# Score scales spread by DMA, inputs stored by partition, and LayerNorm in halves in an attention and feed-forward kernel

## The chip, the cores and the metric

The kernel runs on 8 NeuronCores of one Trainium2 chip. Each core has five engines that run side by side: TensorE (PE), VectorE (DVE), ScalarE (ACT), GpSimd (POOL) and SyncE (SP), which here does nothing but issue DMAs, in order. The cores do not talk to each other. The metric is the device time in microseconds of the slowest core.

## What is computed

For x of shape 4 x 512 x 256 the reference adds to x an attention block and a feed-forward block, both fed with the same layer-normalised x:

```python
xn = _layernorm(x, axis=-1)
x = x + _L0_attn_ref(xn, ...) + _L0_ffn_ref(xn, ...)

# attention: 32 query heads, 4 key/value heads, head size 128
q = (xn @ Wq); k = (xn @ Wk); v = (xn @ Wv)
q = _rms_norm(q, q_norm_w); k = _rms_norm(k, k_norm_w)      # per head
q, k = _apply_rope(q, k, cos, sin)
scores = einsum('bhqd,bhkd->bhqk', q, k) * HD ** (-0.5)     # causal, softmax
out = einsum('bhqk,bhkd->bhqd', attn, v) @ Wo

# feed-forward: operands rounded to fp8 e4m3, hidden size 1024
activations = gelu(qdot(xn, w_gating[0])) * qdot(xn, w_gating[1])
outputs = qdot(activations, w_linear)
```

The norm weights are drawn and are not ones.

## The kernel before

Two cores share a batch row of 512 tokens, and each takes 64 query rows (R0) of each of the NB = 4 blocks of 128 tokens, 256 rows in all, against all 512 keys. The tokens are ordered so that a core's own rows come first in each block.

The kernel is written by hand, one instruction stream per engine. Each stream has a prologue in a fixed order and then loops over t, `body(t)` for t = 1 to 11 and `late_body(t)` for t = 12 to 16. One t handles one pair of heads, n, in several stages at once: scores of pair t+1 (`scores`, then `masked_min` on DVE, `softmax_exp` on ACT, `inverse` on DVE, `normalise` on POOL), transposes of pair t (`transposes`, `pT_high` on ACT, `pT_low` on DVE), weighted values and output projection of pair t-1. fp32 products are made of three passes over a high and a low part (`three_pass`), so that every operand is split by a copy on ACT (`_high`, into fp32r) and a subtraction on DVE or POOL (`_low`).

Queries are made in 16 steps u: step u = 2q + c projects four heads (group q) of 128 query rows (half c, two blocks of 64 rows). `q_squares(u)` (ACT) puts the four heads' sums of squares in q_sumsq, `q_mean_square(u)` (DVE, L717 to L728) adds an epsilon, `q_power(u)` (POOL, L1229 to L1238) raises it to -1/2. In the body t they stand at step t+4. The scale is not put on q but on the score rows: `masked_min` passes q_scale as the scale, one number per partition. In a score tile the 128 partitions are two heads by 64 rows, while q_sumsq has two blocks of 64 rows by four heads. This reordering over partitions is done by q_mean_square: four instructions of 64 partitions by 2, that read one half of the partitions and write another.

Keys and values are projected in four groups g (`k_proj`, `k_rotate`, `k_scale`, `kt_high`, `kt_low`; `v_proj`, ...). `rope_tables` on POOL multiplies cos and sin by the norm weights, which `norm_weights` on DVE (L652 to L657) scales first. The feed-forward weights come in twelve pieces i; in body t = i + 1 DVE rounds piece i with `wf_exponent`, `wf_magic` and, after POOL's `wf_add`, in the next body `wf_round`.

At the start DVE runs, in this order: ln_statistics, ln_moments, ln_variance, (POOL: ln_power), centre(0), centre(1), norm_weights, x_copy(1), xq_low(0), xq_low(1), k_rotate(0). norm_weights waits for norms_in, the two weight rows, which are broadcast from DRAM to 128 partitions (L293). POOL runs ln_power, wq_low(0, 0), wq_low(0, 1), then both rope_tables. ACT starts with wq_high(0, 0), wq_high(0, 1), x_copy(0).

SP issues all loads in one order (L286 to L313). In its loop, `load_wq(q)` waits for wq_lo_done, `load_wf(i)` for wf_done of piece i - 4, `load_wo(k)` for wo_done:

```python
            for t in range(-1, LAST):
                if t % 2 == 0 and 3 <= t // 2 + 4 < NQ:
                    load_wq(t // 2 + 4)
                if WFR <= t < NWF:
                    load_wf(t)
                if t % 2 == 1 and 2 <= (t + 1) // 2 < NWO:
                    load_wo((t + 1) // 2)
```

## Time and profile before

| | |
|---|---|
| median of 3 runs | 209.06 us (208.68 to 211.0) |
| profiled execution, slowest core (core 5) | 207.4 us |
| the eight cores in it | 202.6 to 207.4 us |
| busy: PE, DVE, ACT, POOL | 175.4, 176.4, 130.3, 132.1 us |
| DMA: moved, mean rate | 14.51 MB, 70 GB/s |

The profiled execution is one run of its own; its span is 1.7 us below the median. Busy time of an engine counts from an instruction's start to its end, including what it waits inside the instruction. SPq marks instructions of SP's queue.

### The profile page before, as it was taken

How to read it: one execution, taken by the hardware profiler on the slowest of the kernel's cores; microseconds unless marked ns; L12 is line 12 of the kernel's file. 1: busy time of each engine (PE TensorE's matmuls, PEld its weight loads, DVE VectorE, ACT ScalarE, POOL GpSimd, SP SyncE). 2: the span in 40 equal slices, each digit the busy share in tenths (PEclk: the TensorE clock that was granted, in tenths of full speed). 3: DMA queues.
4: the chain of work that ended last, by engine and by line, in shares of the span. 5: the costliest groups of instructions: out<-in, count | busy, mean ns of one | idle time of the engine just before them, and what ended most of it. 6: DMA issues, size and time to landing. Idle time of an engine off the chain costs nothing.

```text
span 207.4 us, 3758 instructions; the slowest of 8 cores (202.6 to 207.4 us)
## 1 busy us (share of the span) xinstructions
PE 175.4 (85%) x1013; PEld 148.0 (71%) x1013; DVE 176.4 (85%) x487; ACT 130.3 (63%) x499; POOL 132.1 (64%) x148
## 2 busy tenths in 40 slices
PE   6435999984999979998988799988997779699993
PEld 2235888982887868887876688876987568569872
DVE  3407985779999999999999999998999998998562
ACT  2122866786787758686947396775878456457820
POOL 0146895557977988676979886786577844740300
PEclk9965899999699999999999999999999978969998
DMA  5669983300020033103410401130020001200001
GB/s 141 166 128 229 295 222 116 101 0 3 2 101 2 2 104 135 67 3 101 155 51 3 152 0 51 31 127 25 26 95 9 0 0 32 71 5 0 0 0 51
DMA packets 11731, 14.51 MB, mean 70 GB/s; under 512 B 704, under 2 KB 8384, under 8 KB 11712
## 3 DMA queue, kind: packets, MB, share of 16 engines
q1 hardware_dynamic: 11712, 14.29, 23.3%
q8 instruction: 8, 0.13, 0.3%
q14 instruction: 11, 0.09, 0.1%
HBM read 14.02 MB, written 0.26 MB: 69 GB/s over the span
## 4 chain that ended last, share of the span: by engine, by line
DVE 50%; PE 26%; issue 11%; DMA 6%; ACT 4%; SPq 2%; DVEq 1%; ACTq 0%
DVE probs L755 9%; DVE q_meansq L727 8%; PE bank_y L494 6%; DVE pT_lo L778 6%; DMA norm_w<-in_k_w 6%; DVE wg L795 5%; DVE rope_a L660 4%; DVE rope_b L663 3%; DVE wf_pow L785 3%; PE bank_t L457 2%; DVE q_lo L738 2%; PE bank_o L324 1%; PE bank_o L323 1%; PE bank_o L322 1%; PE bank_q L322 1%
## 5 line engine op out<-in xcount | busy, mean ns | idle before, releaser
L1038 ACT ACTIVATE probs<-probs,exp_bias 128x512 f32<-128x512 f32 (+2 forms) x64 | 36.0, 565 | 27.7 <-DVE exp_bias L755 27.5
L1251 POOL TENSOR_SCALAR probs<-probs,inv_sum 128x512 f32<-128x512 f32 (+3 forms) x60 | 36.3, 612 | 25.3 <-DVE inv_sum L764 25.3
L755 DVE CUSTOM_DVE_ANT_0 probs<-bank_s,maskf,q_scale 128x512 f32<-128x512 f32 (+2 forms) x64 | 33.6, 539 | 5.2 <-PE bank_s L324 4.7
L457 PE MATMUL bank_t<-idf,probs 128*128 128x128 f32 x160 | 27.9, 281 | 10.0 <-POOL probs L1251 8.6
L494 PE MATMUL bank_y<-wo_sb,oT 128*128 128x256 f32 x128 | 32.2, 397 | 1.0 <-ACT oT L1065 1.0
L778 DVE TENSOR_TENSOR pT_lo<-bank_t,pT_hi 128x384 fp32r<-128x384 f32 (+1 forms) x64 | 28.5, 448 | 3.3 <-ACT pT_hi L1052 3.3
L457 PEld LDWEIGHTS bank_t<-idf,probs 128*128 128x128 f32 x160 | 19.4, 143 | 16.4 <-POOL probs L1251 12.2
L494 PEld LDWEIGHTS bank_y<-wo_sb,oT 128*128 128x128 f32 x128 | 24.5, 198 | 5.3 <-issue 1.9
L1244 POOL TENSOR_TENSOR rope_a<-rope_a,rope_b 128x512 f32<-128x512 f32 x16 | 20.6, 1288 | 9.3 <-DVE rope_b L663 9.3
L1052 ACT ACTIVATE pT_hi<-bank_t 128x384 fp32r<-128x384 f32 (+1 forms) x64 | 25.1, 417 | 1.1 <-PE bank_t L457 1.1
L1199 POOL TENSOR_TENSOR wq_lo<-wq_raw,wq_hi 128x512 fp32r<-128x512 f32 x16 | 20.5, 1286 | 6.0 <-ACT wq_hi L959 6.0
L322 PE MATMUL bank_s<-kt_hi,q_hi 128*128 128x512 f32 (+2 forms) x48 | 21.4, 445 | 1.7 <-DVE exp_bias L755 1.7
L727 DVE TENSOR_SCALAR q_meansq<-q_sumsq 64x2 f32<-64x2 f32 x64 | 21.7, 339 | 0.7
L1255 POOL TENSOR_TENSOR wf_raw<-wf_raw,wf_pow 128x512 f32<-128x512 f32 x12 | 16.4, 1363 | 4.7 <-DVE wf_pow L790 4.7
L322 PE MATMUL bank_o<-pT_hi,v_hi 128*128 128x512 f32 (+2 forms) x48 | 17.9, 373 | 0.0
L1238 POOL TENSOR_TENSOR q_scale<-q_meansq,neg_half 128x4 f32<-128x4 f32 x16 | 16.7, 1045 | 0.3 <-DVE q_meansq L727 0.3
L324 PE MATMUL bank_o<-pT_hi,v_lo 128*128 128x512 f32 (+2 forms) x48 | 16.8, 350 | 0.0
L323 PE MATMUL bank_o<-pT_lo,v_hi 128*128 128x512 f32 (+2 forms) x48 | 16.7, 348 | 0.0
L324 PE MATMUL bank_s<-kt_hi,q_lo 128*128 128x512 f32 (+2 forms) x48 | 16.6, 345 | 0.0
L323 PE MATMUL bank_s<-kt_lo,q_hi 128*128 128x512 f32 (+2 forms) x48 | 16.6, 345 | 0.0
L322 PE MATMUL bank_q<-wq_hi,xq_hi 128*128 128x512 f32 x28 | 12.9, 460 | 3.2 <-DVE rope_b L663 2.9
L1015 ACT ACTIVATE q_square<-bank_q 128x128 bf16<-128x128 f32 x56 | 14.5, 275 | 0.8 <-PE bank_q L324 0.8
(130 smaller groups left out, 439.0 us busy)
## 6 DMA issues: line engine op xcount, KB each, us to landing
wq_raw<-in_wq SPq DMA_DIRECT2D x8, 512.0 KB, 3.8
wo_sb<-in_wo SPq DMA_DIRECT2D x8, 512.0 KB, 3.5
wf_raw<-in_w_gating SPq DMA_DIRECT2D x8, 256.0 KB, 7.4
wf_raw<-in_w_linear SPq DMA_DIRECT2D x4, 256.0 KB, 2.8
x_sb<-in_x SPq DMA_DIRECT2D x2, 256.0 KB, 3.1
...
```

Of the source, the lines that this page charges most:

```text
L322: pe.matmul(bank_ap, a_hi, b_hi, start=first, stop=False)
L323: pe.matmul(bank_ap, a_hi, b_lo, start=False, stop=False)
L324: return pe.matmul(bank_ap, a_lo, b_hi, start=False, stop=last)
L457: mm = pe.transpose(bank_t[i % 2][:, to:to + P], probs[:, n % 2, first:first + P], idf[:])
L494: mm = pe.matmul(bank_y[:, c * C:(c + 1) * C], oT[:, n % 2, h, c * P:(c + 1) * P], wo_sb[:, k % 2, (2 * n + h) % WOC], start=(n == 0 and h ...
L727: i = dve.tensor_scalar(q_meansq[h * R0:(h + 1) * R0, u % 2, 2 * a:2 * a + 2], src, RMS_EPS * D, None, ALU.add)
L755: dve.tensor_tensor_reduce(probs[:, r, tri(i)], bank_s[i % 2][:, part_of_bank(i)], maskf[:, S - w:S], scale=q_scale[:, q % 3, i // 2, s:s ...
L778: dve.tensor_tensor(p_blocks(pT_lo, r, i, w), bank_t[i % 2][:, at:at + w * P].rearrange("p (j t) -> p j t", t=P), p_blocks(pT_hi, r, i, w) ...
L1038: act.activation(p, p, ACT.Exp, bias=exp_bias[:, n % 2, i:i + 1], scale=-1.0, accum_out=row_sum[:, n % 2, i:i + 1]).then_inc(exp_done[i], 1)
L1052: act.activation(p_blocks(pT_hi, r, i, w), bank_t[i % 2][:, at:at + w * P].rearrange("p (j t) -> p j t", t=P), ACT.Copy).then_inc(pT_hi_do ...
L1244: pool.tensor_tensor(rope_a[:, u % 2], rope_a[:, u % 2], rope_b[:, u % 2], ALU.add).then_inc(q_added, 1)
L1251: pool.tensor_scalar(p, p, inv_sum[:, n % 2, i:i + 1], 1.0, ALU.mult, ALU.mult).then_inc(probs_ready[i], 1)
```

## The change

Three things change; the three-pass products do not.

1. q_mean_square becomes one instruction over 128 partitions by 4, in the order of q_sumsq (ACT writes the four heads' sums in the order 0, 2, 1, 3). q_power writes to a ring q_rstd of NS = 6 steps. A new function on SP, spread_scales(u), waits for q_pow and (from group 3 on) for min_done of the old readers, and issues four SBUF to SBUF DMAs of 64 partitions by 2 numbers, which do the reordering into q_scale. masked_min waits for their landing, q_scaled, in place of q_pow. In SP's order spread_scales(0) and (1) stand behind load_wq(2), (2), (3) and (4) behind load_wq(3), and spread_scales(t + 4) at the head of each t from 1 on.
2. All inputs are stored by the host with the partition first, so that each DMA reads one run per partition (`wq[:, q]`, `wf[:, i]`, ...). Identity, norm weights (already repeated over 128 rows), cos, sin and mask become one tensor `tables`, loaded in three DMAs: the identity, 6 x 128 columns (weights, cos and sin of the keys; tables_in[0]), 3 x 128 columns (cos and sin of the queries, mask; tables_in[1]). The mask is copied into place by DVE (mask_copy).
3. LayerNorm runs by halves of two token blocks: each half has its own statistics, epsilon and pow. xq_low and x_own are one instruction per half where they were two. The order changes: ACT takes x_copy(0) and x_own(0) ahead of wq_high(0, 0), and x_own(1) ahead of wq_high(0, 1); POOL makes the key tables ahead of wq_low(0, 0) and the query tables behind wq_low(0, 1). wf(2) and wf(3) are loaded behind wo(0), wq(2) ahead of it.

The core of the diff:

```diff
+            def spread_scales(u):
+                if not 0 <= u < NU:
+                    return
+                q, c, k = u // RT, u % RT, u % NS
+                sp.wait_ge(q_pow, u + 1)
+                if q >= 3:
+                    for i in (2 * c, 2 * c + 1):
+                        sp.wait_ge(min_done[i], 2 * (q - 2))
+                for h in range(2):
+                    for a in range(2):
+                        sp.dma_start(q_scale[h * R0:(h + 1) * R0, q % 3, c, 2 * a:2 * a + 2],
+                                     q_rstd[a * R0:(a + 1) * R0, k, 2 * h:2 * h + 2]).then_inc(q_scaled[k], 16)
 
             for j in range(2):
-                sp.dma_start(x_sb[:, 2 * j:2 * j + 2], x_rows[:, 2 * j:2 * j + 2]).then_inc(x_in[j], 16)
-            sp.dma_start(idf[:], ident).then_inc(ident_in, 16)
-            sp.dma_start(wk_sb[:, :, 0:D], wk_rows[:, :, 0:D]).then_inc(wk_in[0], 16)
+                sp.dma_start(x_sb[:, 2 * j:2 * j + 2], x[:, 2 * j:2 * j + 2]).then_inc(x_in[j], 16)
+            sp.dma_start(wk_sb[:, 0], wk[:, 0]).then_inc(wk_in[0], 16)
+            sp.dma_start(idf[:], tables[:, 0:D]).then_inc(ident_in, 16)
+            sp.dma_start(given[:, 0:6 * D], tables[:, D:7 * D]).then_inc(tables_in[0], 16)
             load_wq(0)
-            load_tables(0, cos_k, sin_k, 0, NB)
-            for a, row in ((0, q_w), (1, k_w)):
-                sp.dma_start(norm_w[:, a], row.rearrange("(o d) -> o d", o=1).broadcast_to([P, D])).then_inc(norms_in, 16)
-            load_tables(1, cos_q, sin_q, NB, RT)
-            sp.dma_start(wv_sb[:], wv_rows).then_inc(wv_in, 16)
-            sp.dma_start(wk_sb[:, :, D:W4], wk_rows[:, :, D:W4]).then_inc(wk_in[1], 16)
+            sp.dma_start(given[:, 6 * D:9 * D], tables[:, 7 * D:10 * D]).then_inc(tables_in[1], 16)
+            sp.dma_start(wv_sb[:], wv).then_inc(wv_in, 16)
+            sp.dma_start(wk_sb[:, 1:KV], wk[:, 1:KV]).then_inc(wk_in[1], 16)
             load_wq(1)
-            sp.dma_start(maskf[:, S - P:S], mask).then_inc(mask_in, 16)
-            for i in range(WFR):
+            for i in range(2):
                 load_wf(i)
+            load_wq(2)
+            spread_scales(0)
+            spread_scales(1)
             load_wo(0)
-            load_wq(2)
+            load_wf(2)
+            load_wf(3)
             load_own()
             load_wo(1)
             load_wq(3)
+            spread_scales(2)
+            spread_scales(3)
+            spread_scales(4)
 
             for t in range(-1, LAST):
+                if t >= 1:
+                    spread_scales(t + 4)
                 if t % 2 == 0 and 3 <= t // 2 + 4 < NQ:
                     load_wq(t // 2 + 4)
...
-                for h in range(2):
-                    for a in range(2):
-                        src = q_sumsq[a * R0:(a + 1) * R0, u % 2].rearrange("p (j h) -> p j h", h=2)[:, :, h]
-                        i = dve.tensor_scalar(q_meansq[h * R0:(h + 1) * R0, u % 2, 2 * a:2 * a + 2], src, RMS_EPS * D, None, ALU.add)
-                i.then_inc(q_ms, 1)
+                dve.tensor_scalar(q_meansq[:, u % 2], q_sumsq[:, u % 2], RMS_EPS * D, None, ALU.add).then_inc(q_ms, 1)
...
+            def mask_copy():
+                dve.wait_ge(tables_in[1], 16)
+                dve.tensor_copy(maskf[:, S - P:S], mask_in_tables).then_inc(mask_made, 1)
...
-                dve.wait_ge(q_pow, RT * q + i // 2 + 1)
+                u = RT * q + i // 2
+                dve.wait_ge(q_scaled[u % NS], 64 * (u // NS + 1))
...
-            ln_statistics()
-            ln_moments()
-            ln_variance()
+            ln_moments(0)
+            ln_moments(1)
             centre(0)
             centre(1)
             norm_weights()
+            mask_copy()
             x_copy(1)
...
-            wq_high(0, 0)
-            wq_high(0, 1)
             x_copy(0)
             x_own(0, xq_hi, xq_hi_done)
+            wq_high(0, 0)
             x_own(1, xq_hi, xq_hi_done)
+            wq_high(0, 1)
...
-            ln_power()
+            ln_power(0)
+            ln_power(1)
+            rope_tables(norm_w[:, 0], norm_w[:, 1], ck, sk, key_cos, key_sin, NB)
             wq_low(0, 0)
             wq_low(0, 1)
-            rope_tables(2, 3, ck, sk, 0, NB)
-            rope_tables(0, 4, cq, sq, NB, RT)
+            rope_tables(given_w[0], norm_w[:, 2], cq, sq, query_cos, query_sin, RT)
```

## Rows read from the trace of the kernel before

**Rows 1.** Head of the profile page: span, then busy time by engine
```profile
span 207.4 us, 3758 instructions; the slowest of 8 cores (202.6 to 207.4 us)
...
PE 175.4 (85%) x1013; PEld 148.0 (71%) x1013; DVE 176.4 (85%) x487; ACT 130.3 (63%) x499; POOL 132.1 (64%) x148
```

**Rows 2.** Chain of work that ended last: shares of the span, by line
```profile
DVE probs L755 9%; DVE q_meansq L727 8%; PE bank_y L494 6%; DVE pT_lo L778 6%; DMA norm_w<-in_k_w 6%; DVE wg L795 5%; DVE rope_a L660 4%; DVE rope_b L663 3%; DVE wf_pow L785 3%; PE bank_t L457 2%; DVE q_lo L738 2%; PE bank_o L324 1%; PE bank_o L323 1%; PE bank_o L322 1%; PE bank_q L322 1%
```

**Rows 3.** Windows: stretch, length, busy of PE, PEld, DVE, ACT, POOL, clock, DMA share, GB/s
```profile
2.00:8.00 6.00, 4.20 (x13) 1.44 (x11) 2.86 (x12) 0.00 (x1) 1.03 (x1) 1.00 0.83 219
8.00:12.00 4.00, 1.68 (x11) 1.33 (x12) 0.58 (x2) 2.14 (x5) 1.53 (x2) 0.97 0.29 87
...
20.00:28.00 8.00, 8.00 (x54) 7.30 (x53) 7.47 (x17) 5.97 (x32) 6.81 (x9) 0.88 1.00 289
60.00:140.00 80.00, 72.51 (x419) 61.97 (x418) 79.16 (x232) 57.95 (x237) 64.53 (x70) 1.00 0.22 70
```

**Rows 4.** DMA issues: count, KB of each, median us from issue to landing
```profile
wf_raw<-in_w_linear SPq DMA_DIRECT2D x4, 256.0 KB, 2.8
...
out_x<-y_sb SPq DMA_DIRECT2D x1, 256.0 KB, 2.2
...
norm_w<-in_k_w SPq DMA_DIRECT2D x1, 64.0 KB, 11.8
```

**Rows 5.** Waits: who for whom, us in total, times, longest
```profile
DVE norm_w L656 <- DMA norm_w<-in_k_w: 7.9, 1, 7.9
```

**Rows 6.** Timeline of the first 20 us: start, us, engine, line, what
```profile
7.20 1.38 DVE L635 TENSOR_SCALAR x_sb<-x_sb,mv,ln_rstd 128x256 f32<-128x256 f32 x4 [1.15 <-POOL ln_rstd L1204]
...
10.47 2.49 POOL L1199 TENSOR_TENSOR wq_lo<-wq_raw,wq_hi 128x512 fp32r<-128x512 f32 x2 [3.31 <-ACT wq_hi L959]
...
17.13 1.46 POOL L1217 TENSOR_TENSOR ck<-cos_raw,norm_w 128x256 f32<-128x256 f32 x2 [4.18 <-DVE norm_w L656]
18.55 0.77 POOL L1218 TENSOR_TENSOR sk<-sin_raw,norm_w 128x256 f32<-128x256 f32 x1
...
17.64 2.08 PE L356 MATMUL bank_t<-wk_sb,xT 128*128 128x128 f32 x8 [4.26 <-DVE xT L641]
```

**Rows 7.** Timeline from 28 to 35 us: the first scales and their use
```profile
28.98 1.99 POOL L1238 TENSOR_TENSOR q_scale<-q_meansq,neg_half 128x4 f32<-128x4 f32 x2
...
33.69 0.75 DVE L755 CUSTOM_DVE_ANT_0 probs<-bank_s,maskf,q_scale 128x512 f32<-128x512 f32 x1 [0.93 <-PE bank_s L324]
...
34.48 0.73 ACT L1038 ACTIVATE probs<-probs,exp_bias 128x512 f32<-128x512 f32 x1 [1.98 <-DVE exp_bias L755]
```

**Rows 8.** Windows of q_meansq alone: stretch, length, DVE busy, POOL busy, clock, DMA
```profile
45.00:48.00 3.00, 1.92 (x4) 0.00 (x0) 1.00 0.00 0
...
85.00:87.00 2.00, 0.65 (x4) 0.00 (x0) 1.00 0.06 9
```

**Rows 9.** Timeline from 39 to 42 us, POOL and DVE
```profile
39.90 1.30 POOL L1244 TENSOR_TENSOR rope_a<-rope_a,rope_b 128x512 f32<-128x512 f32 x1 [0.54 <-DVE rope_b L663]
...
39.74 1.67 DVE L727 TENSOR_SCALAR q_meansq<-q_sumsq 64x2 f32<-64x2 f32 x4
```

**Rows 10.** Timeline in the loop: a load, q_power and wf_exponent of two bodies
```profile
79.89 0.37 SPq L260 DMA_DIRECT2D wq_raw<-in_wq  x1
...
96.62 1.02 POOL L1238 TENSOR_TENSOR q_scale<-q_meansq,neg_half 128x4 f32<-128x4 f32 x1
...
100.76 0.71 DVE L785 TENSOR_SCALAR wf_pow<-wf_raw 128x512 uint32<-128x512 uint32 x1
...
106.08 1.18 POOL L1238 TENSOR_TENSOR q_scale<-q_meansq,neg_half 128x4 f32<-128x4 f32 x1
...
111.37 1.38 DVE L785 TENSOR_SCALAR wf_pow<-wf_raw 128x512 uint32<-128x512 uint32 x1
```

**Rows 11.** The load_wq line: time from issue to landing
```profile
DMA to landing us min/median/max: 3.4/3.8/14.7
```

**Rows 12.** Timeline of SP from 14 to 19 us
```profile
14.89 3.87 SPq L276 DMA_DIRECT2D wf_raw<-in_w_gating  x4
```

More of the change, by code:

```diff
@@ L967, in x_own @@
                 act.wait_ge(xT_done[half], 1)
[L968 to L971 removed]
+                act.activation(own_half(dst, half), own_tokens(half), ACT.Copy, saturate=False).then_inc(done, 1)
             def k_copy(g):
@@ L1231, in q_power @@
                     return
-                q, c = u // RT, u % RT
                 pool.wait_ge(q_ms, u + 1)
-                if q >= 3:
-                    for i in (2 * c, 2 * c + 1):
-                        pool.wait_ge(min_done[i], 2 * (q - 2))
-                pool.tensor_tensor(q_scale[:, q % 3, c], q_meansq[:, u % 2], neg_half[:], ALU.pow).then_inc(q_pow, 1)
+                if u >= NS:
+                    pool.wait_ge(q_scaled[u % NS], 64 * (u // NS))
+                pool.tensor_tensor(q_rstd[:, u % NS], q_meansq[:, u % 2], neg_half[:], ALU.pow).then_inc(q_pow, 1)
             def q_add(u):
@@ L1366 @@
         values = dict(shared)
-        values["x"] = x[b][keys]
-        for name, rows, n in (("q", queries, R // P), ("k", keys, NB)):
-            values["cos_" + name] = cos_t[rows].reshape(n, P, D // 2).transpose(1, 0, 2)
-            values["sin_" + name] = sin_t[rows].reshape(n, P, D // 2).transpose(1, 0, 2)
-        values["ident"] = ident
-        values["mask"] = np.concatenate([hidden] * parts, axis=0)
+        values["x"] = x[b][keys].reshape(NB, P, C).transpose(1, 0, 2)
+        turns = [t[rows].reshape(n, P, D // 2).transpose(1, 0, 2).reshape(P, -1)
+                 for rows, n in ((keys, NB), (queries, R // P)) for t in (cos_t, sin_t)]
+        values["tables"] = np.concatenate([ident, *norms, *turns, np.concatenate([hidden] * parts, axis=0)], axis=1)
         in_maps.append({f"in_{k}": np.ascontiguousarray(values[k]) for k in _INS})
```

156 lines of the change are left out of this document (77 added, 79 removed).

## The prediction, made before the changed kernel was run

> **What bounds the kernel now.** I read the views in this order: head of the page, chain, windows, waits, and then the early and the looped stretch in order of time. The profiled execution spans 207.4 us, with VectorE (DVE) and TensorE busy 85% each [rows 1]. The chain puts one DMA beside the instructions, norm_w<-in_k_w, with 6% of the span, and q_meansq L727 with 8% [rows 2]. The windows split the time in two. From 60 to 140 us DVE is busy 79.16 of 80 us and TensorE 72.51, so there DVE sets the pace, and TensorE is only 7.5 us behind over eight bodies. Before 20 us no engine does: the DMAs move 219 GB/s from 2 to 8 us, only 87 GB/s with a DMA share of 0.29 from 8 to 12 us, and 289 GB/s from 20 to 28 us [rows 3]. In the slow stretch the weight rows broadcast from DRAM are under way; the second takes 11.8 us to land [rows 4], and DVE waits 7.9 us for it [rows 5]. Behind that wait, in DVE's order, stands x_copy(1); TensorE waits for it with the second half of k_proj(0), which starts at 17.64 [rows 6], and everything after follows.
>
> **Start: layout, halves, order.** Now x (512 KiB), wk group 0 (128), the identity (64) and the first table part (384) come first: 1088 KiB = 1.11 MB, in DMAs of 128 whole rows, without a broadcast. At the bounds of 219 and 289 GB/s, counted from 2 us, the part lands at 7.1 or 5.8 us; with wq (512) and the second part (192) it is 1.84 MB, 10.4 or 8.4 us [rows 3]. LayerNorm by halves starts centre(0) about 1.2 us before its 7.20 us [rows 6] and ends centre(1) near 7.8: it costs a second pow on POOL (some 1 us, hidden behind DVE's centre(0)). norm_weights then ends near 8.3, mask_copy waits for the second part, and x_copy(1) stands behind both: it ends between 9.5 and 11, I take 10, against 17.6. But that is not what comes through. q_proj(0) needs wq_lo, and POOL now makes the key tables first. These are two L1217, one L1218 and one L1219, 1.46 + 2 x 0.77, less the overlaps 2.9 us; the two wq_low take 2.49 us [rows 6]. From 8.3 us that is 11.2, then 13.7. Before, q_proj(0) started at about 19.4, when the second half of k_proj(0) (2.08 us) had passed. Gain 5.7 us; if the tables come only at 10.4, 3.3; if POOL's port waits vanish, 6.5. xq_low and x_own, two instructions made one, lie beside POOL's 13.7 us. The later wv, wk and wq(1) parts are 3.3 MB in all by 13.4 to 17 us, and are wanted from 17.5 on: nothing.
>
> **Scales by DMA, the first use.** q_power(0) and q_power(1) end at about 29.98 and at 30.97, and masked_min(0,3) started at 33.69 [rows 7]. It now needs eight small DMAs. An undisturbed issue takes 0.37 us [rows 10], 0.41 with the step to the next, so the eighth is issued at 29.98 + 7 x 0.41 = 32.9, and lands 1.3 (the output's 2.2 us less its 0.26 MB at 289 GB/s) to 2.6 us later [rows 3, 4], at 34.2 to 35.5: 0.5 to 1.8 us late; with three waits of SP I take 1.5. ScalarE idled 1.98 us before this exp [rows 7] and is full behind it, so the delay stays. Queued behind these waits on SP are wo(0), wf 2 and 3, own rows, wo(1), wq(3): they are used from 43 us on, at most 1 us late, behind idle ScalarE. Nothing. Also wq(4) now stands behind the scales of step 4: it lands about when wq_high(4,0) wants it.
>
> **One q_meansq for four.** An undisturbed step costs 0.65 us for its four and would cost one quarter of that: 0.5 us less. But a step can cost 1.67 or 1.92 us [rows 8, 9], since one of the four meets a POOL instruction: in step 2 the later ones were issued after POOL had begun its rope_a at 39.90, and the group lasts to 41.41, POOL's rope_a to 41.20 [rows 9]. A single one, the first of its step at 39.74, is through before. I count 1.45 for step 2 and 1.7 for step 3 (both on the chain), 0.4 for step 4 (k_scale waits for POOL's k_add anyway), nothing for 0 and 1 (q_low waits for ScalarE): 3.6 in all. In the loop eight steps give 0.5 each, 4.0; the last three, beside a nearly full TensorE, I take at 1.5 together: 5.5, between 3 (TensorE takes over) and 8.
> The page "SBUF — State Buffer" of the Trainium skill (section "Who interferes with whom") calls the port pair of DVE and GpSimd an exclusive lock, so that the later one blocks for the other's whole instruction. The trace agrees at 39.90 us. If the long ones were instead the price of this write, each step would keep it and the 3.6 would be 1.5.
>
> **Feed loads behind the scales.** This is what the change costs. In SP's loop spread_scales(t+4) stands ahead of load_wq and load_wf(t), and waits for q_power(t+4), which POOL ends late: for t = 4 at 96.62 + 1.02 = 97.64. Then four issues, 1.7 us with waits, then wq(6), then wf(4). Before, wq(6) left at 79.89 and wf(4) behind it [rows 10]. A wq load takes 3.4 us at best [rows 11]; 0.26 MB behind it at 289 GB/s adds 0.9. wf(4) lands at 97.64 + 1.7 + 4.3 = 103.6, and DVE's wf_exponent wants it at 100.76 [rows 10]: 2.9 us late. Queued behind it are the rest of DVE's body, and soon POOL, ScalarE and TensorE. Where no wq goes ahead (t = 8 and 10), the load needs 1.7 + 2.8 (a linear load [rows 4]) = 4.5 us against the same 3.1 us between q_power's end and wf_exponent: 1.4 late. In odd bodies DVE leaves 4.1 us (t = 5: from 107.26 to 111.37 [rows 10]): 0.4 late. Two of the first kind (4, 6), two of the second, four odd: 5.8 + 2.8 + 1.6 = 10.2. Some of it returns: while DVE stands, POOL runs out of work, and wf_exponent and wf_magic (0.71 us and more, with port waits in it) lose about 0.7 us in each even body; and in later bodies q_power ends a little earlier, some 1.4 us together. I take 6, bounds 3.5 and 10. load_wo has a body and more in hand; wq arrives up to 0.7 us late at ScalarE, which has idle time after it: nothing.
>
> **Sum.** -5.7 + 1.5 - 3.6 - 5.5 + 6.0 = -7.3 us on 207.4. The median of the runs is 209.06, 1.7 above the profiled span; I carry that: 201.8 us.
>
> **Rivals.** A, the feed loads are hidden: DVE's wait at wf_exponent sums to under 1 us, as slack in the bodies takes it; then 195.8, with TensorE as the floor. For it: DMA share of only 0.22 in the loop [rows 3]. Against: each time is worked out from a fixed order of SP, and DVE has no idle time to give. B, the start gives half: tables or wq land at the rate of the first 8 us and POOL's order holds q_proj(0) up: 2.5 to 3.5 us instead of 5.7, about 204.5. C, the other side: SP's issues become the bound. Four wf issues took 3.87 us in a full queue [rows 12]. If a small DMA costs SP 0.97 us and not 0.41, a group takes 3.9, not 1.7, and each of the eight feed loads comes 2.2 later: some 7.5 x 2.2 = +16, 218 us. It decides from about 0.65 us per issue on, where the added 1 us on each feed load eats the gain. Against: the loop's queue is empty, issues there take 0.37 [rows 10].
> The skill's page "DMA: Bandwidth & Descriptors" (section "Bandwidth") warns that transfers under 64 KB are descriptor-dominated and gives about 0.68 us of engine time to its smallest. Estimated from that page, a group would hold the queues 2.7 us and delay each feed load by about 1 us: near 209, the border of C. No row of this trace has such a transfer.
>
> **How the numbers follow.** Forecast 0.56, A 0.13, B 0.17, C 0.09 (half of it beyond 1% slower after a milder form), something else 0.05. The range is 196.5 to 207: it leaves out C and the far end of A. About 1% is what a measurement of this kernel can tell from no change. Faster by over 1% (under 207.0): 0.83; within 1%: 0.08; slower: 0.09.
>
> **What would show it.** Right: DVE's wait for norm weights gone, x_copy(1) near 10 us, q_proj(0) near 13.7, no DMA rate dip at 8 to 12 us; q_meansq 16 times with about 3 to 5 us in all; DVE waits for wf_raw of 2 to 3 us in the bodies of wf 4 and 6, about 1 in 8 and 10; masked_min(0,3) waiting for a q_scale DMA. Wrong: no DMA wait in the loop (A); the first table part after 9 us, or ScalarE waiting for wq first (B); issues of q_scale over 0.65 us (C); TensorE busy over 95% in 60 to 140 us, so that the q_meansq gain is lost.

## The result, and the profile after

| | median | ratio to the kernel before, 95% interval |
|---|---|---|
| kernel before (5 runs) | 209.12 us (208.68 to 211.0) | |
| changed kernel (5 runs) | 220.88 us (219.0 to 221.38) | 1.0542 (1.046 to 1.0624) |

The change makes the kernel 5.4% slower. The prediction said 201.8 us, faster; the time lies outside its range. The profiled execution of the changed kernel spans 216.8 us, 4.1 below its median; the comparisons of single terms below are made on spans. It counts as a slow execution, since the four cores of its slowest core's die span 215.2 us in the median at a clock of 0.935 and the other four 211.8 us at 0.950, but the waits on which the account below rests are there on both: DVE's waits for wf_raw sum to 15.3 to 16.8 us on each of the eight cores. First the page of it: head, DMA packets, the chain by line, and part 6 (count, KB of each, median us to landing).

```profile
span 216.8 us, 3773 instructions; the slowest of 8 cores (210.7 to 216.8 us)
...
PE 178.9 (83%) x1013; PEld 150.8 (70%) x1013; DVE 157.9 (73%) x439; ACT 130.6 (60%) x495; POOL 130.8 (60%) x149
...
DMA packets 10884, 14.56 MB, mean 67 GB/s; under 512 B 5744, under 2 KB 6640, under 8 KB 10864
...
DMA wf_raw<-in_wf 11%; SPq L296 9%; DMA wq_raw<-in_wq 6%; POOL wf_raw L1264 5%; POOL q_rstd L1247 4%; POOL probs L1260 3%; DVE wf_pow L798 3%; DVE probs L768 2%; DVE pT_lo L791 2%; PE bank_y L513 2%; DVE wf_pow L803 1%; PE bank_t L476 1%; POOL k_a L1238 1%; ACT probs L1048 1%; POOL k_rstd L1234 1%
...
wf_raw<-in_wf SPq DMA_DIRECT2D x12, 256.0 KB, 3.8
q_scale<-q_rstd SPq DMA_DIRECT2D x64, 0.5 KB, 1.8
```

DVE is busy 157.9 us against 176.4 [rows 1]: the 18.5 us that the change takes off it are really gone. But the chain, which was DVE work before [rows 2], now leads through feed loads (11%), the issues of the scale DMAs on SP (9%, L296) and wq loads (6%). The waits name the same places (who for whom, total, times, longest):

```profile
DVE wf_pow L798 <- DMA wf_raw<-in_wf: 15.7, 7, 3.9
...
ACT wq_hi L971 <- DMA wq_raw<-in_wq: 12.7, 6, 3.8
...
DVE probs L768 <- DMA q_scale<-q_rstd: 4.2, 1, 4.2
...
DVE maskf L752 <- DMA given<-in_tables: 3.2, 1, 3.2
```

The windows have the columns of [rows 3]:

```profile
2.00:8.00 6.00, 3.53 (x12) 1.25 (x10) 2.88 (x12) 0.00 (x1) 1.34 (x2) 1.00 0.92 201
8.00:12.00 4.00, 2.25 (x16) 1.81 (x16) 1.23 (x5) 1.01 (x2) 2.27 (x5) 1.00 0.96 280
...
60.00:140.00 80.00, 71.35 (x400) 61.14 (x398) 68.93 (x195) 55.78 (x230) 59.49 (x65) 0.96 0.21 60
```

The dip at 8 to 12 us is gone (280 GB/s against 87). From 60 to 140 us DVE is busy 68.93 us against 79.16 and TensorE 71.35 against 72.51 [rows 3]: nobody sets the pace there, the engines stand for loads while the DMA share is only 0.21. The transfers are not short of bandwidth; they leave late.

**Where it is late.** The timeline around the load of wf(4) (start, length, engine, line, what; SPq is SP's queue):

```profile
95.71 1.02 POOL L1247 TENSOR_TENSOR q_rstd<-q_meansq,neg_half 128x4 f32<-128x4 f32 x1
...
96.75 2.38 SPq L296 DMA_DIRECT2D q_scale<-q_rstd  x4
99.18 0.58 SPq L266 DMA_DIRECT2D wq_raw<-in_wq  x1
99.81 0.43 SPq L278 DMA_DIRECT2D wf_raw<-in_wf  x1
...
103.82 0.43 DVE L798 TENSOR_SCALAR wf_pow<-wf_raw 128x512 uint32<-128x512 uint32 x1 [3.89 <-DMA wf_raw<-in_wf]
```

q_power(8) ends at 96.73, SP's wait opens, four issues take until 99.13, wq(6) and wf(4) follow, and DVE, ready at 99.93, stands 3.89 us. Six more such waits lie between 114.81 and 183.66 (0.64, 3.21, 1.74, 2.82, 3.16 and 0.20 us): 15.7 in all.

**The account by stages.** The starts of masked_min(2,3) and masked_min(12,3), ten loop bodies apart, in the changed kernel, then in the kernel before:

```profile
58.57 0.74 DVE L768 CUSTOM_DVE_ANT_0 probs<-bank_s,maskf,q_scale 128x512 f32<-128x512 f32 x1
...
162.47 0.75 DVE L768 CUSTOM_DVE_ANT_0 probs<-bank_s,maskf,q_scale 128x512 f32<-128x512 f32 x1 [0.24 <-PE bank_s L343]
```

```profile
57.45 0.74 DVE L755 CUSTOM_DVE_ANT_0 probs<-bank_s,maskf,q_scale 128x512 f32<-128x512 f32 x1
...
155.74 0.73 DVE L755 CUSTOM_DVE_ANT_0 probs<-bank_s,maskf,q_scale 128x512 f32<-128x512 f32 x1
```

Up to the first of them the changed kernel is 1.1 us later, over the ten bodies 5.6 (103.90 against 98.29), behind them 2.7 (54.3 against 51.7 to the end of the span): together the 9.4 us between the spans.

### The profile page after: what moved, and what is told of

Its sections match the earlier page's. It is cut to its first block, busy times and chain, and to the rows that moved or that the text cites. A ratio compares the mean times of both kernels' runs of the same rounds, so it can differ in the third digit from the quotient of the medians.

```text
span 216.8 us, 3773 instructions; the slowest of 8 cores (210.7 to 216.8 us)
## 1 busy us (share of the span) xinstructions
PE 178.9 (83%) x1013; PEld 150.8 (70%) x1013; DVE 157.9 (73%) x439; ACT 130.6 (60%) x495; POOL 130.8 (60%) x149
## 4 chain that ended last, share of the span: by engine, by line
POOL 17%; DMA 17%; DVE 16%; SPq 9%; issue 9%; PE 8%; ACT 6%; DVEq 0%; POOLq 0%; ACTq 0%
DMA wf_raw<-in_wf 11%; SPq L296 9%; DMA wq_raw<-in_wq 6%; POOL wf_raw L1264 5%; POOL q_rstd L1247 4%; POOL probs L1260 3%; DVE wf_pow L798 3%; DVE probs L768 2%; DVE pT_lo L791 2%; PE bank_y L513 2%; DVE wf_pow L803 1%; PE bank_t L476 1%; POOL k_a L1238 1%; ACT probs L1048 1%; POOL k_rstd L1234 1%
## 5 line engine op out<-in xcount | busy, mean ns | idle before, releaser
L1260 POOL TENSOR_SCALAR probs<-probs,inv_sum 128x512 f32<-128x512 f32 (+3 forms) x60 | 35.1, 592 | 19.1 <-DVE inv_sum L777 19.1
L476 PE MATMUL bank_t<-idf,probs 128*128 128x128 f32 x160 | 28.6, 287 | 16.2 <-DVE pT_lo L791 7.5
L791 DVE TENSOR_TENSOR pT_lo<-bank_t,pT_hi 128x384 fp32r<-128x384 f32 (+1 forms) x64 | 28.5, 448 | 4.7 <-ACT pT_hi L1062 4.7
L513 PE MATMUL bank_y<-wo_sb,oT 128*128 128x256 f32 x128 | 30.6, 382 | 1.0 <-ACT oT L1075 1.0
L1264 POOL TENSOR_TENSOR wf_raw<-wf_raw,wf_pow 128x512 f32<-128x512 f32 x12 | 15.9, 1322 | 18.6 <-DVE wf_pow L803 18.6
L513 PEld LDWEIGHTS bank_y<-wo_sb,oT 128*128 128x128 f32 x128 | 23.4, 190 | 4.8 <-issue 1.8
L798 DVE TENSOR_SCALAR wf_pow<-wf_raw 128x512 uint32<-128x512 uint32 x12 | 7.6, 629 | 15.7 <-DMA wf_raw<-in_wf 15.7
L341 PE MATMUL bank_o<-pT_hi,v_hi 128*128 128x512 f32 (+2 forms) x48 | 18.9, 393 | 0.0
L971 ACT ACTIVATE wq_hi<-wq_raw 128x512 fp32r<-128x512 f32 x16 | 10.0, 626 | 12.7 <-DMA wq_raw<-in_wq 12.7
L343 PE MATMUL bank_o<-pT_hi,v_lo 128*128 128x512 f32 (+2 forms) x48 | 17.4, 362 | 0.0
L342 PE MATMUL bank_o<-pT_lo,v_hi 128*128 128x512 f32 (+2 forms) x48 | 17.3, 361 | 0.0
L1247 POOL TENSOR_TENSOR q_rstd<-q_meansq,neg_half 128x4 f32<-128x4 f32 x16 | 16.6, 1038 | 0.0
## 6 DMA issues: line engine op xcount, KB each, us to landing
wv_sb<-in_wv SPq DMA_DIRECT2D x1, 512.0 KB, 10.4
```

The lines of the kernel that those rows point to most:

```text
L341: pe.matmul(bank_ap, a_hi, b_hi, start=first, stop=False)
L342: pe.matmul(bank_ap, a_hi, b_lo, start=False, stop=False)
L343: return pe.matmul(bank_ap, a_lo, b_hi, start=False, stop=last)
L476: mm = pe.transpose(bank_t[i % 2][:, to:to + P], probs[:, n % 2, first:first + P], idf[:])
L513: mm = pe.matmul(bank_y[:, c * C:(c + 1) * C], oT[:, n % 2, h, c * P:(c + 1) * P], wo_sb[:, k % 2, (2 * n + h) % WOC], start=(n == 0 and h ...
L791: dve.tensor_tensor(p_blocks(pT_lo, r, i, w), bank_t[i % 2][:, at:at + w * P].rearrange("p (j t) -> p j t", t=P), p_blocks(pT_hi, r, i, w) ...
```

## The experiments

Ratios are to the kernel before, run on the same chip beside each; intervals are 95%. **Theory**: the loss is SP's order. Whatever stands behind a scale group's wait leaves late, by the wait and by the price of the issues. **Rival**: the small DMAs themselves hurt (they are late for masked_min, or disturb the other transfers), wherever they stand. A third question is what the other two parts, layout and q_meansq, are worth without this.

**Loop: loads first.** In SP's loop the group moves behind the loads of the same t:

```diff
             for t in range(-1, LAST):
-                if t >= 1:
-                    spread_scales(t + 4)
                 if t % 2 == 0 and 3 <= t // 2 + 4 < NQ:
...
                     load_wo((t + 1) // 2)
+                if t >= 1:
+                    spread_scales(t + 4)
```

> The changed kernel with one edit: in SP's loop the loads of a t stand ahead of its group of four scale DMAs, not behind it. Theory 1 (the loss is the feed loads' place behind the scales: DVE waits 15.7 us in all for wf_raw, ScalarE some 5.5 us for wq_raw in the loop): those waits go, DVE's wait for wf_raw is under 1 us, and the time falls from about 221 to 205 to 208 us. Theory 2 (the loss is the scale DMAs themselves, their landing and the traffic they put on the queues): the waits for wf_raw shrink by less than a third and the time stays above 217.

Measured: 203.56 us, ratio 0.9768 (0.9707 to 0.9829). All 64 DMAs are still there, in groups of the same 2.38 us, and their price is gone with the order: no wait for wf_raw is left. The bodies tell how much. From masked_min(6,3) to masked_min(14,3), where all the waits of the changed kernel lie, it takes 95.4 us and this kernel 79.4: 15.9 less, and the waits were 15.7. So a wait of DVE there lengthens its body by its whole length. The wait of masked_min(0,3) for its scales is left (4.2 us).

**All loads first.** As before, and in the prologue too wo(0), wf(2), wf(3), own rows and wo(1) stand ahead of the first two groups, and wq(4) right behind wq(3), ahead of the group of step 2.

```diff
             load_wq(2)
-            spread_scales(0)
-            spread_scales(1)
             load_wo(0)
...
             load_wo(1)
+            spread_scales(0)
+            spread_scales(1)
             load_wq(3)
+            load_wq(4)
             spread_scales(2)
```

> As the run before, and in the prologue too: wo(0), wf(2), wf(3), the own rows and wo(1) ahead of spread_scales(0), and wq(4) ahead of spread_scales(2). Theory 1: ScalarE's wait of 3.8 us for wq(3) goes (2.3 MB no longer go ahead of it after 33 us), some 2 to 3 us less than the run before, 202 to 205. The wait of masked_min(0,3) for its scales (4.2 us) stays. Theory 2: no difference from the run before.

Measured: 198.24 us, ratio 0.9509 (0.9452 to 0.9566): better than expected. In the changed kernel SP stands from 16.2 us to 27.92, and then everything comes at once. Its timeline, with those who wait behind it:

```profile
27.92 5.00 SPq L296 DMA_DIRECT2D q_scale<-q_rstd  x8
32.97 0.58 SPq L272 DMA_DIRECT2D wo_sb<-in_wo  x1
...
37.40 0.43 SPq L266 DMA_DIRECT2D wq_raw<-in_wq  x1
...
34.26 0.75 DVE L768 CUSTOM_DVE_ANT_0 probs<-bank_s,maskf,q_scale 128x512 f32<-128x512 f32 x1 [4.16 <-DMA q_scale<-q_rstd]
...
46.24 0.63 ACT L971 ACTIVATE wq_hi<-wq_raw 128x512 fp32r<-128x512 f32 x1 [3.79 <-DMA wq_raw<-in_wq]
```

wq(3) is issued at 37.40, last behind 1.8 MB, and ScalarE stands 3.79 us for it. With the loads ahead of the groups that wait is gone, and the timeline of this kernel has masked_min(2,3) and masked_min(12,3) at

```profile
54.72 0.74 DVE L769 CUSTOM_DVE_ANT_0 probs<-bank_s,maskf,q_scale 128x512 f32<-128x512 f32 x1
...
146.09 0.75 DVE L769 CUSTOM_DVE_ANT_0 probs<-bank_s,maskf,q_scale 128x512 f32<-128x512 f32 x1
```

that is 3.9 us before the changed kernel at the first, and 91.4 us apart: 6.9 less than the kernel before over ten bodies. This is what one q_meansq for four is worth, but for some 0.4 us: with layout and LayerNorm alone (below) the ten bodies take 97.9 us, where the kernel before takes 98.3. Its window from 60 to 140 us has the columns of [rows 3] and shows two nearly full engines again:

```profile
60.00:140.00 80.00, 76.15 (x450) 65.97 (x449) 78.10 (x210) 60.83 (x244) 66.82 (x73) 1.00 0.24 67
```

**Only the prologue.** The prologue of the kernel above, the loop of the changed one, which keeps the group ahead of its loads:

```diff
             load_wo(1)
+            spread_scales(0)
+            spread_scales(1)
             load_wq(3)
+            load_wq(4)
...
             for t in range(-1, LAST):
                 if t >= 1:
                     spread_scales(t + 4)
```

> The changed kernel with the prologue's loads alone ahead of the scales (and wq(4) ahead of spread_scales(2)), the loop as in the change. Theory 1 (two separate losses, the prologue's wq(3) of some 5 us and the loop's feed waits of 16): 214 to 216.5 us, with the wait of ScalarE for wq(3) gone and all of DVE's waits for wf_raw left. Rival (both are one queue effect): little change, 219 or more, or the loop's waits shrink too.

Measured: 218.16 us, ratio 1.045 (1.0369 to 1.0531): a smaller gain than expected, and its interval overlaps that of the changed kernel. The early stretch gains as it should (masked_min(2,3) at 54.32, 4.2 earlier), but the end does not follow. DVE's waits for wf_raw stay (15.3 us). A window of the late part, this kernel first, then the changed one, shows a second thing (the clock is the last column but two):

```profile
115.00:180.00 65.00, 59.10 (x308) 50.87 (x307) 50.58 (x143) 41.72 (x148) 39.37 (x46) 0.80 0.20 57
```

```profile
115.00:180.00 65.00, 53.87 (x305) 45.35 (x304) 50.34 (x136) 40.33 (x148) 40.41 (x47) 0.93 0.17 47
```

A mean of 0.80 says that TensorE ran a good part of this stretch at 1.2 and not at 2.4 GHz, after stops of up to 5.1 us in DVE's order; nearly the same number of matmuls keeps it busy 5.2 us longer. In the kernel with all loads first the clock from 60 to 140 us was 1.00. So part of the loss may come back through the clock. The cores of this one execution say how much: cores 4 and 5, at a mean clock of 0.94, span 212.9 and 210.8 us, although DVE waits 17.5 and 16.0 us for wf_raw there; the six others, at 0.88, span 213.0 to 215.4 us with waits of 13.8 to 15.5. That is some 2 us for the clock. No run here separates the two.

**Layout and LayerNorm alone.** The changed kernel with the four q_meansq instructions of before, and masked_min waiting for q_power; no scale DMA.

```diff
-            spread_scales(0)
-            spread_scales(1)
...
-                dve.tensor_scalar(q_meansq[:, u % 2], q_sumsq[:, u % 2], RMS_EPS * D, None, ALU.add).then_inc(q_ms, 1)
+                for h in range(2):
+                    for a in range(2):
+                        src = q_sumsq[a * R0:(a + 1) * R0, u % 2].rearrange("p (j h) -> p j h", h=2)[:, :, h]
+                        i = dve.tensor_scalar(q_meansq[h * R0:(h + 1) * R0, u % 2, 2 * a:2 * a + 2], src, RMS_EPS * D, None, ALU.add)
...
-                dve.wait_ge(q_scaled[u % NS], 64 * (u // NS + 1))
+                dve.wait_ge(q_pow, u + 1)
```

> The changed kernel with the scales as before: four q_meansq instructions on DVE, q_power straight into q_scale, no scale DMAs; layout, tables, LayerNorm by halves and the new orders kept. Theory 1 (the start gains 3.1 us at q_proj(0), as the trace of the changed kernel shows, and nothing in it costs): 205 to 207 us. Rival (the layout or the new order is itself a part of the loss, as x lands 1.4 us later): 208 or more.

Measured: 206.6 us, ratio 0.9892 (0.9854 to 0.993). The start is worth 2.3 us, not the 5.7 forecast. masked_min(0,3) starts at 30.70 here, against 33.69 [rows 7].

**Scale DMAs alone.** The kernel before with spread_scales, one q_meansq and the waits that go with them, in the change's places of SP's order; inputs and LayerNorm as before.

```diff
             load_wq(2)
+            spread_scales(0)
+            spread_scales(1)
             load_own()
...
             for t in range(-1, LAST):
+                if t >= 1:
+                    spread_scales(t + 4)
...
-                dve.wait_ge(q_pow, RT * q + i // 2 + 1)
+                u = RT * q + i // 2
+                dve.wait_ge(q_scaled[u % NS], 64 * (u // NS + 1))
```

> The kernel before with the scales by DMA alone, at the places of SP's order that the change gives them; layout and start as before. Theory 1: all of the loss is here: the DVE waits for wf_raw of 15 us or so, the late first scales, less some 8 us of q_meansq, come to 218 to 226 us. Rival (the layout has a share of the loss): under 215.

Measured: 217.13 us, ratio 1.0381 (1.0299 to 1.0463). The loss belongs to this part, and the layout does not cause it. The two alone multiply to 0.9892 x 1.0381 = 1.027, and together they give 1.0542: some 5.7 us more. One difference is that here wf(2), wf(3) and wo(0) leave ahead of the first groups. The run of the prologue alone moved those loads and more and got back 2 to 3 us; the rest of this interaction stays open.

**Norm weights as plain rows.** The kernel before; only the two norm weight rows come as 128 rows each, instead of one row broadcast.

```diff
-                sp.dma_start(norm_w[:, a], row.rearrange("(o d) -> o d", o=1).broadcast_to([P, D])).then_inc(norms_in, 16)
+                sp.dma_start(norm_w[:, a], row).then_inc(norms_in, 16)
```

> The kernel before with one edit: the two norm weight rows come as 128 equal rows from DRAM instead of one row broadcast. Theory 1 (the stretch of 87 GB/s and the landing at 16.5 us on the slowest cores are the broadcast's): the weights land at 12 to 13 us on all cores, q_proj(0) starts near 16 us on all, and the time falls by as much as with the whole layout (206.6, ratio 0.989). Rival (the slow stretch has another cause, such as the many DMAs of 1 KB rows): no change, 208.5 or more.

Measured: 206.91 us, ratio 0.989 (0.9853 to 0.9927), the same as the whole of layout and LayerNorm. Its DMA rows and its second window (slowest core):

```profile
norm_w<-in_q_w SPq DMA_DIRECT2D x1, 64.0 KB, 5.0
norm_w<-in_k_w SPq DMA_DIRECT2D x1, 64.0 KB, 6.0
```

```profile
8.00:12.00 4.00, 1.41 (x12) 1.04 (x11) 1.08 (x3) 2.14 (x5) 1.61 (x2) 1.00 0.93 266
```

The row that took 11.8 us [rows 4] lands in 6.0, and the rate is 266 GB/s where it was 87. One line of the layout brings all of its gain; the rest of it (tables in two DMAs, weights by partition, LayerNorm by halves) cannot be told from nothing. The traces of all eight cores say where it comes from. The second broadcast row lands in 11.6 to 12.1 us on cores 1, 3, 5 and 6 of the kernel before, where q_proj(0) starts at 19.2 to 19.7, and in 7.9 to 8.5 us on the other four, where it starts at 15.5 to 16.1. As plain rows it lands in 6.0 to 7.3 us on all eight, and q_proj(0) starts at 15.2 to 16.1. The gain is that of the four slow cores.

**Two DMAs a step.** Half of the scales go to rows in which they already lie. POOL copies the whole of q_rstd to q_scale (0.19 us), and only the two parts that cross the halves go by DMA.

```diff
-                    for a in range(2):
-                        sp.dma_start(q_scale[h * R0:(h + 1) * R0, q % 3, c, 2 * a:2 * a + 2],
+                    a = 1 - h
+                    sp.dma_start(q_scale[h * R0:(h + 1) * R0, q % 3, c, 2 * a:2 * a + 2],
...
-                pool.tensor_tensor(q_rstd[:, u % NS], q_meansq[:, u % 2], neg_half[:], ALU.pow).then_inc(q_pow, 1)
+                pool.tensor_tensor(q_rstd[:, u % NS], q_meansq[:, u % 2], neg_half[:], ALU.pow).then_inc(q_raised, 1)
...
+                pool.tensor_copy(q_scale[:, q % 3, c], q_rstd[:, u % NS]).then_inc(q_pow, 1)
```

> The changed kernel with two scale DMAs a step instead of four: POOL copies q_rstd into q_scale whole (the diagonal blocks need no move between partitions), and only the two crossing blocks go by DMA; SP's order as in the change. Theory 1 (each feed load comes late by what SP spends on issuing the group, 0.64 us for each small DMA): DVE's waits for wf_raw fall by 1.3 us each, from 15.7 to some 7 us, and masked_min(0,3) waits some 2.5 us less: about 221 - 10 = 211 us. Rival (what makes the loads late is the wait for q_power, not the price of the issues): the waits fall by under 0.5 us each, 217 or more.

Measured: 208.27 us, ratio 0.9964 (0.9919 to 1.001), with the change's order: half the issues take back the whole loss. Its waits for wf_raw fall to half, from the 15.7 us with four:

```profile
DVE wf_pow L795 <- DMA wf_raw<-in_wf: 7.8, 6, 2.7
```

**Loads first and two DMAs.** The edits of all loads first and of two DMAs a step, as shown above.

> The kernel with all loads ahead of the scales (198.2 us), and with two scale DMAs a step. With the feed waits gone only the first use is left of the issue price: masked_min(0,3) waits 4.7 us there, and comes 2.5 us earlier with four issues fewer. Theory 1: 195 to 197 us. Rival (the first wait is landing time, not issue time, or POOL's extra copies cost as much): 198 us or more.

Measured: 196.9 us, ratio 0.9416 (0.9348 to 0.9485). With the loads ahead, the two DMAs left out bring only 1 to 2 us more (the intervals of the two overlap), where they brought 12 in the change's order. It is the same number of DMAs less in both: their price is not in the transfers but in who stands behind them. In the loop the rival falls with this and with the first run. At the first use a part of it is left: there DVE waits 4.7 us with four DMAs a step and loads first, and 2.6 with two.

**The price of an issue.** The kernel with all loads first, and at its end, in an idle queue, five groups of four DMAs into free memory, each group waited for. Each differs from the one before it in one or two things.

```diff
+            for n in range(4):
+                sp.dma_start(free[:, n * P:(n + 1) * P], tables[:, n * P:(n + 1) * P]).then_inc(priced[0], 16)
...
+                sp.dma_start(free[0:R0, 600 + 2 * n:602 + 2 * n], tables[0:R0, n * P:n * P + 2]).then_inc(priced[1], 16)
...
+                sp.dma_start(free[R0:P, 620 + 2 * n:622 + 2 * n], q_rstd[0:R0, n, 0:2]).then_inc(priced[2], 16)
...
+                sp.dma_start(free[0:R0, 640 + 2 * n:642 + 2 * n], q_rstd[0:R0, n, 0:2]).then_inc(priced[3], 16)
...
+                sp.dma_start(free[:, 660 + 4 * n:664 + 4 * n], q_rstd[:, n]).then_inc(priced[4], 16)
```

> The kernel with all loads ahead of the scales; at its end, while SP has nothing else to issue, five groups of four DMAs into a free part of wq_raw, each group waited for before the next: 128 rows by 128 numbers from DRAM, 64 by 2 from DRAM, 64 by 2 from the other half of the partitions in SBUF, 64 by 2 from the same partitions, 128 by 4 from SBUF. It settles which property makes a scale DMA cost 0.60 us of SP against 0.37 to 0.43 of a load. Theory 1 (SBUF as source, with scattered rows of 8 bytes): the DRAM groups follow each other at 0.40 to 0.48 us, the three SBUF groups at 0.60 to 0.64. Rival (half the partitions, 64 rows): both 64-row groups cost 0.6, and the 128-row group from SBUF 0.45. The time itself does not tell anything (the groups may end behind the output).

The line view of each group (duration of an issue in ns, least, median, most). They are, in order: 128 rows of 512 bytes from DRAM; 64 rows of 8 bytes from DRAM; 64 rows of 8 bytes from SBUF to the other 64 partitions; the same to the same partitions; 128 rows of 16 bytes from SBUF.

```profile
L339 SPq DMA_DIRECT2D wq_raw<-in_tables x4: 432/432/432, 166.4 to 167.8; - x4
...
L342 SPq DMA_DIRECT2D wq_raw<-in_tables x4: 500/597/597, 170.8 to 172.7; - x4
...
L345 SPq DMA_DIRECT2D wq_raw<-q_rstd x4: 484/596/877, 174.8 to 176.9; - x4
...
L348 SPq DMA_DIRECT2D wq_raw<-q_rstd x4: 461/597/597, 178.7 to 180.5; - x4
...
L351 SPq DMA_DIRECT2D wq_raw<-q_rstd x4: 482/602/603, 182.2 to 184.0; - x4
```

An issue of tiny rows costs 0.60 us, one of 512-byte rows 0.43. Neither the source in SBUF nor the 64 rows makes the price: both explanations that I had written down fell. What the four dear groups share is the size of a row, and with it that of the whole transfer (0.5 to 2 KB against 64); no group here separates these two. Groups of four take 2.4 to 2.7 us against 1.85; the first issue of a tiny group took 0.46 to 0.50, the others 0.60. That 128 tiny rows in one DMA cost no more than 64 shows that the price is one of issues, not of rows.

**wq ahead of the tables.** On all loads first: wq(0) leaves ahead of the first table part, POOL makes wq_low first, and DVE takes x_copy and xq_low ahead of norm_weights and the mask.

```diff
-            sp.dma_start(given[:, 0:6 * D], tables[:, D:7 * D]).then_inc(tables_in[0], 16)
             load_wq(0)
+            sp.dma_start(given[:, 0:6 * D], tables[:, D:7 * D]).then_inc(tables_in[0], 16)
```

> The kernel with all loads ahead of the scales, and wq(0) ahead of the first table part; DVE takes x_copy(1) and xq_low ahead of norm_weights and mask_copy, POOL wq_low ahead of the key tables. Tests which part holds q_proj(0) up (16 us on the slowest cores). Theory 1 (the forecast's start was missed because wq and the tables land at 11 to 12.5 us, and x_copy(1) stands behind the mask): q_proj(0) starts 2 to 3 us earlier, the key tables come later, and 0 to 2 us stay: 196 to 198.3 us. Rival (the tables' chain is the bound, and their delay costs more): 199 or more.

Measured: 198.39 us, ratio 0.9499 (0.9437 to 0.9562): no gain over 198.24. q_proj(0) does start at 13.4 us instead of 16.0, but masked_min(0,3) then waits 4.6 us for its scales, and of the 2.6 us 1.9 are left at masked_min(2,3) (52.86 against 54.72). These are the slowest cores; in the median of the eight, q_proj(0) starts 2.2 us earlier (13.3 against 15.5) and masked_min(2,3) 0.7 (52.8 against 53.5). The runs show none of it.

**First two steps without DMAs.** On loads first and two DMAs: steps 0 and 1 take the four q_meansq of before, and q_power writes q_scale itself.

```diff
-            spread_scales(0)
-            spread_scales(1)
...
+                if u < DIRECT:
+                    pool.tensor_tensor(q_scale[:, 0, u], q_meansq[:, u % 2], neg_half[:], ALU.pow).then_inc(q_pow, 1)
+                    return
```

> The kernel with all loads first and two DMAs a step (196.9 us), with steps 0 and 1 as before: four q_meansq on DVE straight into q_scale, no DMA. Theory 1: the four-instruction steps 0 and 1 lie under DVE's idle time (2.7 us before q_lo of step 0), the wait of 2.6 us of masked_min(0,3) for its scales goes, and most of it comes through: 194.5 to 196 us. Rival (the wait was hidden behind q_proj(2) and (3) on TensorE, or POOL's order takes it back): 196.5 or more.

Measured: 198.52 us, ratio 0.948 (0.942 to 0.9539): no gain. In its timeline DVE spends

```profile
24.57 3.49 DVE L740 TENSOR_SCALAR q_meansq<-q_sumsq 64x2 f32<-64x2 f32 x8
28.10 0.42 DVE L751 TENSOR_TENSOR q_lo<-bank_m,q_hi 128x256 fp32r<-128x256 f32 x1
```

so q_lo(0) starts at 28.10 instead of 26.63. Of these 1.5 us the four q_meansq cost 0.6: on all eight cores q_lo(0) comes 3.5 us behind the first q_meansq, and 2.9 where it is a single one. The rest was there before. masked_min(0,3) starts at 32.06, only 0.4 before the kernel that does wait for DMAs (32.43), and masked_min(2,3) 1.4 behind it (54.62 against 53.26).

The rival written down before the run holds: that wait was mostly hidden. Here masked_min(0,3) comes 4.0 us behind q_lo(0), and masked_min(2,3) 26.1 to 26.7. With two DMAs a step masked_min(0,3) comes 5.0 behind it on seven cores, and masked_min(2,3) is no later for it (25.8 to 25.9). The tenths between them may be the clock of this stretch, this kernel first, then the one with two DMAs (the clock is the last column but two):

```profile
40.00:50.00 10.00, 8.47 (x54) 7.88 (x53) 7.54 (x24) 8.02 (x35) 7.90 (x12) 0.81 0.02 3
```

```profile
40.00:50.00 10.00, 8.30 (x58) 7.40 (x56) 8.89 (x28) 9.76 (x45) 9.13 (x13) 1.00 0.03 3
```

With four DMAs (all loads first) masked_min(0,3) comes 7.3 to 7.9 us behind q_lo(0), and masked_min(2,3) 27.9 to 28.5. So a first use 1 us late cost nothing at masked_min(2,3), and what went beyond came through.

**Both of these together.** Two DMAs a step and none in steps 0 and 1, all loads first, wq ahead of the tables: the edits shown above.

> As the run before, with wq(0) ahead of the tables and DVE's and POOL's start in that order. Alone that order moved q_proj(0) from 16 to 13.4 us and left the time at 198.4, with masked_min(0,3) waiting for its scales. With that wait gone the 1.5 to 2 us should come through: 193 to 195 us. Rival (the time goes again, in the key tables that come later or in the tail): equal to the run before.

Measured: 197.29 us, ratio 0.9414 (0.9364 to 0.9464). masked_min(0,3) starts at 29.66, 2.8 earlier than with loads first and two DMAs, masked_min(2,3) at 52.49, 0.8 earlier, and the ratio is the same. Both stand 5.8% below the kernel before, and are the best of the study. What is won at the start beyond this does not come through. On the profiled core TensorE's clock takes back a part: the first q_meansq is 2.2 us earlier (21.49 against 23.71), the scores of the second pair of heads only 0.1 (35.71 against 35.85). From 25 to 36 us the granted clock is 0.79 on this core and 1.00 on core 0 of the same execution, which needs 12.7 us for the same distance where this one needs 14.2.

## Why the prediction was wrong

The terms of its sum on spans, with what the runs show in their place (minus is faster):

| term | forecast | shown | from |
|---|---|---|---|
| start | -5.7 | -2.1 | first q_meansq at 23.97 against 26.06 on the two slowest cores (q_proj(0) at 16.28 against 19.37, -3.1); -2.3 in the runs of layout alone |
| scales, first use | +1.5 | +2.1 | first q_meansq to masked_min(2,3): 30.9 us with four DMAs and all loads first, 28.8 with two; DVE's wait itself is 4.2 |
| q_meansq, steps 2 to 4 (shown: 0 to 4) | -3.6 | -2.2 | the same distance: 28.8 us with two DMAs and all loads first, 31.0 with layout alone; -0.6 of it in steps 0 and 1 |
| q_meansq, loop | -5.5 | -8.0 | ten bodies 6.9 less, the two behind them 1.1 less (all loads first) |
| feed loads | +6.0 | +15.7 | waits at wf_exponent |
| ScalarE and wq(3) | 0 | +3.8 | wait at wq_high |
| sum | -7.3 | +9.3 | the spans differ by +9.4 |

Over the eight cores the distances of the second and third row are 30.9 to 31.4 us (four DMAs), 28.8 (two DMAs, 29.6 on one core) and 30.9 to 31.3 (layout alone, 31.0 on the core whose clock stayed at 1.00).

The terms were the right ones, with one exception; their sizes were not.

**Feed loads: the step that failed.** It stands in two terms. A group was taken at 1.7 us, from an issue of 0.37 and a step of 0.41 [rows 10]. That row is a load of long rows, issued after a pause. Behind one another tiny issues cost 0.60 each and the group 2.4, and the load behind it 0.58 instead of 0.37. With 0.7 us more for each of eight groups my 10.2 become 15.8; 15.7 were measured. That the two sums meet to 0.1 is partly luck: the single waits would be 3.6, 1.1, 3.6, 1.1, 2.1, 1.1, 2.1 and 1.1 us, and were 3.9, 0.6, 3.2, 1.7, 2.8, 0, 3.2 and 0.2. The second term was the 4 us that "return". Nothing returned: the kernel with loads first in the loop has the same bodies without the waits, and they are shorter by the whole 15.7. q_power did end earlier, as I had said (96.73 instead of 97.64). But what came earlier with it was DVE's own arrival at wf_exponent (99.93 instead of 100.76): an instruction that waits for a chain which starts in its own body gains nothing when both move. The other waits of ScalarE for wq (12.7 us in all, 3.8 of it for wq(3)) add nothing to this, since the bodies differ by the waits for wf_raw alone.

**"Nothing", at most 1 us, for what is queued behind the first scales.** I looked for the use of each load and not for their sum. SP stands 11.7 us, and then all of them leave at 33 to 38 us; the last, wq(3), is 3.8 us late at ScalarE, which is not idle there. Moving them gave 5.4 us (0.9768 to 0.9509).

**First use.** DVE stood 4.2 us for the scales, not 1.5. The eight issues took 5.0 us and not 3.3: 1.7 more, the same price again. And DVE is ready 2.2 us behind q_power(0) (30.10 against 27.92), where masked_min(0,3) came 3.7 behind it before (33.69 against 29.98 [rows 7]): 1.5 more. Of these, 0.6 come from the shorter q_meansq, and 0.9 DVE had stood idle before, for TensorE's scores [rows 7]. The last issue begins at some 32.3 and masked_min(0,3) at 34.26: the landing, 1.8 us in the median, was in the range that I had (1.3 to 2.6). So masked_min(0,3) starts 0.6 later than before, with q_proj(0) 3.1 earlier. But "so the delay stays" was wrong for half of it: about 2.1 us of the 4.2 are left at masked_min(2,3).

**Start.** The tables' first part landed at 9.2 us, not at 5.8 to 7.1. I counted the bytes ahead of it (1.11 MB). By the two windows 201 x 6 and 280 x 1.2 give 1.5 MB moved by then, so some 0.4 MB of the loads issued behind it had moved before it landed. x_copy(1) started at 13.09 behind mask_copy, which waited for the second part until 12.94 (forecast 10.4 at most). And 19.4 us was only the slow half of the cores. In the timelines of the kernel before q_proj(0) starts on core 0, and on core 5, at

```profile
15.97 0.77 PE L322 MATMUL bank_q<-wq_hi,xq_hi 128*128 128x512 f32 x1
```

```profile
19.37 0.77 PE L322 MATMUL bank_q<-wq_hi,xq_hi 128*128 128x512 f32 x1
```

and so on four cores each (15.5 to 16.1, 19.2 to 19.7). In the changed kernel it starts at 15.2 to 17.6 on the eight: the gain is that of the slow four, and the others gained nothing. And of the 3.1 us between the two slowest cores 2.1 are left at the first q_meansq. The q_proj(0) forecast for the changed kernel (13.7) came true only with wq ahead of the tables (13.4), where it was worth nothing in the runs.

**q_meansq.** Right in its mechanism. In the loop it was undersized: of the 6.9 us over ten bodies, eight bodies give 0.64 to 0.67 each, since one instruction also leaves out the steps between four. The late bodies gain too. In steps 2 to 4 it was oversized, 3.6 against some 1.5.
The line view of the changed kernel has the durations:

```profile
L737 DVE TENSOR_SCALAR q_meansq<-q_sumsq x16: 155/158/1253, 24.0 to 173.6; 128x4 f32<-128x4 f32 x16
```

Most take 0.16 us, those of steps 2 to 4 too; in steps 5 and 6 one still takes 1.13 and 1.25. These began 0.16 and 0.50 us behind an instruction of POOL (wf_add) and ended with it (66.02 against 66.00, 76.81 against 76.78). The first of the two:

```profile
64.73 1.27 POOL L1264 TENSOR_TENSOR wf_raw<-wf_raw,wf_pow 128x512 f32<-128x512 f32 x1 [0.36 <-DVE wf_pow L803]
...
64.89 1.13 DVE L737 TENSOR_SCALAR q_meansq<-q_sumsq 128x4 f32<-128x4 f32 x1
```

That agrees with the rule of the Trainium skill's page "SBUF — State Buffer" (section "Who interferes with whom") on which the larger value for the early steps hung: the long ones were not the price of this write. The time gained there is all the same near the 1.5 us of the other reading, for another reason: other engines set the pace. In step 4 DVE is through earlier and then waits 1.40 us for POOL's k_a:

```profile
57.42 1.24 DVE L706 TENSOR_SCALAR k_a<-k_a,k_rstd 128x128 f32<-128x128 f32 x4 [1.40 <-POOL k_a L1238]
```

**The rivals.** C named the mechanism and its side. Its price, 0.97 us for an issue, was too high and its border, 0.65, too: at 0.60 to 0.63 the kernel is already 5% slower. The border was worked out from a sum that had the two optimistic terms in it, the 4 us that return and the free wq(3). A is refuted by the waits, B (the start gives half) is true and beside the point.
The estimate from the Trainium skill's page "DMA: Bandwidth & Descriptors" (section "Bandwidth"), 2.7 us for a group, was nearer to the 2.4 measured than my 1.7. That is luck, as it is a time of the DMA engines: what the group holds up is SP's queue and not the transfers, since the DMA share was 0.21. The same page of the Trainium skill says (section "Issuing engines are not separate DMA queues") that the time on the sequencer to start a DMA is usually small relative to the DMA itself. Here it is not: an issue of 0.60 us belongs to a landing of 1.8 us, and four in a row take 2.4.
